# Asking for x behind a chunk's tanh in place of behind its first layer

### What does this kernel compute?

```python
q = jnp.broadcast_to(queries[:, None, :], (B, L, twoD))
feats = jnp.concatenate([q, user_behaviors, q - user_behaviors, q * user_behaviors], axis=-1)
h = jax.nn.sigmoid(jnp.einsum('blf,fh->blh', feats, w1) + b1)      # 512 -> 80
h = jax.nn.sigmoid(jnp.einsum('blh,hk->blk', h, w2) + b2)          # 80 -> 40
scores = jnp.einsum('blk,ko->blo', h, w3) + b3
scores = jnp.where(valid, scores, NEG_LARGE)
attn = jax.nn.softmax(scores, axis=1)
return jnp.sum(attn * user_behaviors, axis=1)
```

### What does the change do?

A load of x for chunk i waited until the first layer of chunk i-4 was done. It now waits until the tanh of chunk i-4 is done. Nothing else differs.

```diff
             def load_x(i):
                 if i >= AHEAD:
 
-                    sp.wait_ge(z1_mm, 2 * (i - AHEAD + 1))
+                    sp.wait_ge(t1_done, 2 * (i - AHEAD + 1))
                 if i >= XBUF:
 
                     sp.wait_ge(pooled, ((i - XBUF) // BATCH + 1) * BATCH * CHUNK)
```

### What did one profiled run look like?

The page is one execution under the profiler, slowest core; times in us unless marked ns, Lnnn a source line. Parts: engine busy times, 40 slices in busy tenths (PEclk is TensorE's granted clock), DMA queues, the critical chain, the costliest instruction groups (busy, mean ns, idle before and its releaser), DMA issues.

```text
span 150.1 us, 7727 instructions; the slowest of 8 cores (147.3 to 150.1 us)
## 1 busy us (share of the span) xinstructions
PE 144.3 (96%) x3048; PEld 92.2 (61%) x3048; DVE 118.2 (79%) x596; ACT 117.7 (78%) x342; POOL 117.6 (78%) x158
## 2 busy tenths in 40 slices
PE   6987999999999999999999999999999999999993
PEld 2345776666666666667476665676566666666682
DVE  7932476799797979798887979799797979899642
ACT  3095879887897989887878988787888988888820
POOL 0999947989898998989797997989798898982000
PEclk9999999999999999999999999999999999999998
DMA  5899987988978788787887878876977787660010
GB/s 119 194 290 264 254 235 170 305 243 236 285 208 256 231 241 244 199 234 206 267 218 202 271 198 302 241 226 174 280 215 239 218 235 227 192 196 4 4 33 9
DMA packets 13108, 31.39 MB, mean 209 GB/s; under 512 B 1800, under 2 KB 3720, under 8 KB 13072
## 3 DMA queue, kind: packets, MB, share of 16 engines
q1 hardware_dynamic: 13072, 30.90, 71.1%
HBM read 30.76 MB, written 0.13 MB: 206 GB/s over the span
## 4 chain that ended last, share of the span: by engine, by line
PE 83%; DMA 10%; SPq 2%; DVE 2%; issue 1%; ACT 0%; ACTq 0%
PE bank L684 41%; PE bank L712 13%; PE bank L697 13%; DMA xs<-in_xT 8%; PE bank L812 5%; PE bank L746 3%; PE bank L750 3%; PE bank L789 2%; SPq L363 2%; DMA early_sb<-in_early 2%; DVE wx L533 1%; PE bank L724 1%; PE bank L728 0%; DVE w_qac L530 0%; PE bank L761 0%
## 5 line engine op out<-in xcount | busy, mean ns | idle before, releaser
L498 ACT ACTIVATE t<-bank,bias 128x200 f32<-128x200 f32 x256 | 88.8, 438 | 18.7 <-PE bank L684 13.0
L684 PE MATMUL bank<-xs,wx 128*32 128x200 f32 (+1 forms) x1536 | 80.5, 336 | 1.3 <-DMA xs<-in_xT 1.0
L609 DVE SCALAR_TENSOR_TENSOR xs<-xs,bank 128x200 f32<-128x200 f32 x224 | 65.5, 354 | 3.0 <-PE bank L812 2.8
L684 PEld LDWEIGHTS bank<-xs,wx 128*32 128x32 f32 (+1 forms) x1536 | 48.0, 105 | 30.9 <-issue 15.8
L429 POOL TENSOR_TENSOR wx<-wx_raw,w_xbc 128x320 f32<-128x320 f32 x63 | 55.3, 877 | 5.3 <-PE bank L684 0.4
L419 POOL TENSOR_TENSOR wx_raw<-early_sb,later_sb 128x320 f32<-128x320 f32 x48 | 34.8, 725 | 0.0
L697 PE MATMUL bank<-t,mid_sb 128*32 128x400 f32 x248 | 27.5, 499 | 0.3 <-issue 0.3
L712 PE MATMUL bank<-t,w_rest 128*32 128x200 f32 x496 | 27.6, 333 | 0.0
L448 ACT ACTIVATE t<-bank,bias 128x400 f32<-128x400 f32 x31 | 18.7, 604 | 6.4 <-PE bank L697 5.5
L712 PEld LDWEIGHTS bank<-t,w_rest 128*32 128x32 f32 x496 | 17.5, 110 | 4.5 <-issue 0.3
L609 DVE DVE_READ_ACCUMULATOR xs<-xs,bank 128x1 f32 x224 | 17.8, 79 | 0.0
(11 more groups left out here) (62 smaller groups left out, 84.1 us busy)
## 6 DMA issues: line engine op xcount, KB each, us to landing
xs<-in_xT SPq DMA_DIRECT2D x60, 400.0 KB, 4.8
natural_sb<-in_natural SPq DMA_DIRECT2D x8, 256.0 KB, 5.7
xs<-in_xT SPq DMA_DIRECT2D x8, 200.0 KB, 5.9
natural_sb<-in_natural SPq DMA_DIRECT2D x8, 160.0 KB, 5.2
valid_i<-in_masks SPq DMA_DIRECT2D x32, 18.8 KB
later_sb<-in_later SPq DMA_DIRECT2D x1, 204.5 KB, 6.8
early_sb<-in_early SPq DMA_DIRECT2D x1, 194.0 KB, 2.9
mid_sb<-in_mid SPq DMA_DIRECT2D x1, 112.5 KB, 6.9
```

The source lines that it names most:

```text
L498: last = nc.scalar.activation(t1[:, i % T1BUF, j, :], z1_of(i, n)[:, m * L:(m + 1) * L], ACT.Tanh, bias=bias1[:, j, i:i + 1], scale=0.5)
L609: nc.vector.scalar_tensor_tensor(x_of(u), x_of(u), 1.0, wide_of(q)[c][:, m * L:(m + 1) * L], ALU.mult, ALU.mult, accum_out=pooled_sb[:, u: ...
L684: last = nc.tensor.matmul(z1_of(i, n)[at:at + units, m * L:(m + 1) * L], wx[:, i % WBUF, j, h:h + units], x_of(i * CHUNK + j), start=True, ...
```

### What were the times without the change?

| | |
|---|---|
| time, median of 3 runs | 152.15 us (151.46 to 153.47) |
| time of the profiled execution | 151.88 us |
| its span, slowest core (core 7) | 150.1 us |
| spans of all cores | 147.3 to 150.1 us |
| granted TensorE clock | 0.997 to 1.000 of full speed |
| TensorE busy | 144.3 us, 96% |
| VectorE / ScalarE / GpSimd busy | 118.2 / 117.7 / 117.6 us |
| TensorE busy between 20 and 140 us | 119.57 of 120 us |
| read from HBM by one core | 30.76 MB |
| median landing of a 400 KB load of x | 4.8 us |

### What happened to the run time?

The edit cost 1.2% of the run time.

The changed kernel takes 153.66 us (153.42 to 156.21), against 151.81 us before: ratio 1.0119, 95% interval 1.0062 to 1.0176. A second comparison on another occasion gave 155.10 against 151.39 us, ratio 1.0226 (1.0155 to 1.0297). The change makes the kernel slower, by 1.2% in the first and 2.3% in the second comparison; the two intervals meet between 1.0155 and 1.0176. In some executions the cores of one die are slower, or the time is over 1.5% above the kernel's fastest; the medians count these, the ratios, intervals and mean spans do not, so a ratio need not be the quotient of two medians.

What follows compares the result with a forecast made beforehand. TensorE was taken to bound the kernel, so only an x landing late costs time. The terms 0.9 + 1.1 + 1.0 + 0.6 = 3.6 us on 152.15 gave 155.7 us, between 153.0 and 158.5.

Steps and rivals of the forecast that it cites:

- a request for x that comes 1.1 us later: Each request moves from the end of a chunk's first layer to the end of its tanh, 1.1 us later.
- a median x that still has room: In the steady part, room falls from 7.15 to 6.05 us; after a 4.9 us landing about 1.1 us stays.
- 0.9 us at the start: x for chunk 4, already on the chain, comes one tanh (1.1 us) later; a crowded queue hides some, 0.9 us counted.
- 1.1 us for x of chunk 49 behind a load of masks: x asked for at 103.96 already holds TensorE for 0.81 us; the full 1.1 us shift comes on top.
- 1.0 us for the other chunks behind masks: The other chunks behind masks lose some of their room first, then cost an estimated 1.0 us together.
- 0.6 us for a few slow landings: A handful of slow landings of x, late by 0.1 to 0.3 us each, cost 0.6 us.
- landings stay as long as they were: Landings of x were taken at 4.9 us in the median and 6.5 at most, also after the change.
- The rival that fewer bytes in flight give the shift back: Each landing shortens by about the shift, only the start pays: 152.8 us; ending within 2% was given 0.39.
- the slowest x: Slowest landings, next to the loads of natural_sb and the masks, come up to 0.45 us late.

### Why the prediction had the direction right and the size too large

The prediction was 3.6 us more, from a request for x that comes 1.1 us later, a median x that still has room (time from its landing to its first weight load), and four terms for the places without room: 0.9 us at the start, 1.1 us for x of chunk 49 behind a load of masks, 1.0 us for the other chunks behind masks, 0.6 us for a few slow landings. The changed kernel was compared twice: 1.8 us more (ratio 1.0119) and 3.7 us more (1.0226). The first is half of the forecast, the second as much as the forecast.

The main cause of the slowdown is that x lands after TensorE wants it at a few chunks, above all behind the loads of masks. In the mean of the cores TensorE waited 1.42 and 1.72 us for x behind chunk 10 in the two traces of the changed kernel, against 0.15 us before; 1.01 and 1.24 us of it stand at the six chunks whose x is the next to be asked for behind a load of masks. With the later requests from chunk 12 on alone the kernel took 1.0106 times the time of before; with only the 12 requests late that stand just in front of and just behind a load of masks it was 1.0106 as well. With each request from chunk 12 on tied to a tanh too, but to that of the chunk five in front in place of four, those waits were 0.00 us and the ratio 1.0038. With requests 1.74 us later that do not depend on ScalarE it was 1.0236, with 2.96 us of waits.

Point by point:

- That the request moves by 1.1 us was right: 1.08 us in the median.
- That the median x keeps about 1.1 us of room was right: 2.16 us became 1.16 to 1.18.
- That landings stay as long as they were was right behind the start: 4.70 us before, 4.64 and 4.65 after, in the median. The rival that fewer bytes in flight give the shift back did not come about there; at the start it did, for x of chunk 4.
- The start was put at 0.9 us. With only the requests for chunks 4 to 11 late the kernel took 1.0029 times as long (0.4 us, interval -0.1 to 1.0) and the mean span was 0.6 us longer. The mechanism was partly wrong. x of chunk 4 was asked for at 8.6 instead of 7.5 us, but took 4.6 to 4.9 us instead of 5.8 in the mean of the cores, and landed at 13.2 to 13.5 us, where it had been 13.3. Its shorter transfer hid that delay nearly whole; the loss arose with the chunks behind it: x of chunks 6 and 7 landed 1.0 to 1.9 us later, and chunk 8 began 0.4 to 0.8 us later.
- The step that failed most is the full 1.1 us for x of chunk 49, behind a load of masks. It was read on the slowest core, where that x landed with no room left, and applied as if every core stood so. In the mean of the cores that x still had 0.72 us of room and held TensorE up by 0.15 us, since only some cores had used it up. After the change it held TensorE up by 0.57 and 0.41 us, so the term was worth 0.3 to 0.4 us for an average core.
- The prediction also said that x of chunk 49 already held TensorE for 0.81 us before. That was a misreading: 0.81 us is the idle time of the weight loads, which run ahead. The matmuls before it, on the same core, end at 107.98 + 0.86 = 108.84 us and the next begin at 108.93, so TensorE stood still for 0.09 us (and it was busy for 119.57 of the 120 us between 20 and 140). The sum does not change by it, as the 1.1 us came on top either way:

```profile
107.98 0.86 PE L697 MATMUL bank<-t,mid_sb 128*32 128x400 f32 x8
...
108.93 1.22 PE L684 MATMUL bank<-xs,wx 128*32 128x200 f32 x24
```

- The other late x were put at 1.0 + 0.6 = 1.6 us. All waits for x behind chunk 10 but those of chunk 49 rose by 0.85 and 1.3 us in the mean of the cores. These terms were 1.9 and 1.2 times too large. The shape was off as well: the slowest x were to be up to 0.45 us late, while single waits reached 1.61 us in the first trace and 3.05 us in the second.
- What the prediction left out is that SyncE's own issuing gets longer. Between the requests for x in front of and behind a load of masks it issues the masks, and at some of them a piece of natural_sb; that took 1.92 us before in the mean of six such places and eight cores, 2.0 to 2.2 us in the five traces in which these requests were late, and 1.8 to 1.9 us in the four in which they were not. Ahead of chunk 25 it was 2.0 us before, 2.4 and 3.5 us with the change. Why it gets longer is not shown.
- The sum started from one core's trace and added every term to it. The time is that of the slowest of 8 cores, and another core is slowest each time: the slowest was 1.5 us above the mean of the cores before, and 1.7 us and 2.5 us with the change. A little over half of what sets 1.2% and 2.3% apart is this spread (0.8 of 1.5 us in the slowest core's span), and the few executions of each comparison do not settle where between them the kernel lies.

The Trainium skill says in "DMA: Bandwidth & Descriptors", section "Anatomy of one DMA — SWDGE (gpsimd) path", that a wait on a semaphore takes place on the issuing sequencer before dispatch, not in the DMA engines. The trace agrees for the loads that SyncE issues here: on one core of the changed kernel SyncE asked for x of chunk 24 at 51.78 us, 1.1 us behind the end of the first layer of chunk 20, and only then issued the piece of natural_sb (at 52.16) and the masks (at 53.71), which wait for no tanh, and x of chunk 25 (at 57.02). A later wait of one load moves every load behind it in the program order.

What stays open: with the tie one chunk earlier from chunk 12 on and no wait for x at all, the time was still 0.4% (0.1 to 0.7) above before. And with the 40 steady requests away from the masks late, the time was 0.9% above before, while its trace shows waits for x of 0.20 us only. Neither is explained. Pauses of TensorE that wait for nothing (last section) add up to 0.53 and 0.81 us in the mean of the cores in these two traces, against 0.27 us before, and may be part of it; one trace of each kernel does not show that the change makes them more frequent.

### What carries over to other kernels?

A request that moves later costs nothing until the room between landing and use is gone, so look for the smallest rooms, not the median, and look on every core. Here they were where other loads stand in the issuing engine's program order between two loads of x: right behind the masks the median room was 1.45 us before and 0.15 to 0.21 us after, elsewhere 2.2 to 2.4 and 1.2 to 1.3 us. A stall read on the slowest core is not the stall of every core; size such a term by the room in all of them. And read it on the matmuls' row, not on the weight loads'. Where the slowest of 8 cores sets the time, rare long waits on one of them count more than their mean.

### What did the runs show that was not expected?

TensorE sometimes stops with nothing to wait for. Timeline of the kernel in which only the 40 requests away from the masks are late, core 4, 18 to 28 us, and its stretches (us, busy us by engine, granted clock, DMA share, GB/s):

```profile
22.25 0.52 PE L697 MATMUL bank<-t,mid_sb 128*32 128x400 f32 x1 [2.10 <-issue]
```

```profile
15.00:20.00 5.00, 5.00 (x126) 3.38 (x118) 2.93 (x11) 4.02 (x12) 4.76 (x7) 1.00 0.97 272
20.00:25.00 5.00, 2.90 (x43) 2.02 (x44) 0.86 (x5) 1.67 (x5) 0.44 (x1) 0.81 0.41 148
25.00:30.00 5.00, 5.00 (x87) 3.59 (x79) 1.84 (x5) 3.86 (x12) 4.40 (x6) 0.85 0.37 99
30.00:40.00 10.00, 10.00 (x224) 6.41 (x220) 8.40 (x50) 8.28 (x26) 7.98 (x12) 1.00 0.81 252
```

The granted clock is 0.81 in the stretch with the 2.10 us of standing still and 0.85 in the next, so part of them ran at the lower of its two levels, 1.2 GHz; between 25 and 30 us TensorE did 87 matmuls in 5 us of being busy, against 126 in the 5 us from 15 us on and 224 in the 10 us from 30 us on. A pause can thus cost more than itself. This is the only one of the 80 cores traced on which the clock fell while the chunks were worked on; it stayed at 1.00 through the 3.05 us wait for x shown above.

The ten traces hold 38 pauses of TensorE's matmuls of over 0.3 us (0.34 to 2.10) that the profile puts down to no wait, four of them in the kernel before. In each the matmuls go on 1.25 to 1.63 us after a transfer of the queue that carries 24 instruction transfers ended. Such a transfer ends about every 5.8 us, so by chance one pause in fifteen would end so. Late instructions therefore look like the cause; no run tested it. The Trainium skill says in "Runtime: NRT & Kernel Launch", section "Instruction fetch mechanics", that instructions come in blocks of 16 KiB by DMA and that this is mostly hidden. The trace agrees on the size (24 transfers, 0.39 MB). If the pauses come from it, it was hidden in most places here, and not in these 38.
